# An attention-and-experts kernel on one core: another interleaving of two token batches, and six small edits on VectorE

## The chip, the cores and the metric

One core of a Trainium2 chip runs the program. The metric is the device time of one execution, in microseconds (us). The engines' names are those of the profile: PE is TensorE, DVE VectorE, ACT ScalarE, POOL GpSimd, SP the queue that issues the large DMAs.

## The reference

The input is x of shape (4, 512, 256), with 8 heads of 32 channels. It is cut here to the lines that matter.

```python
q, k, v = (short_conv_silu(x @ W, c) for W, c in ((Wq, cq), (Wk, ck), (Wv, cv)))   # 4 taps along time
q, k = l2norm(q), l2norm(k); beta = sigmoid(x @ Wb)
def step(S, inp):                                   # delta rule, over 512 tokens
    u = b_[..., None] * (v_ - einsum('bhk,bhkv->bhv', k_, S))
    S = S + einsum('bhk,bhv->bhkv', k_, u)
    return S, einsum('bhk,bhkv->bhv', q_, S)
o = o * rsqrt(mean(o * o) + 1e-5) * norm_w
x = layernorm(x + o @ Wo)
probs = softmax(x @ Wr); topk_w, topk_idx = top_k(probs, 2); topk_w /= sum(topk_w)
h = silu(x @ Wg[e]) * (x @ Wu[e])                   # 8 experts, 176 columns each
x = layernorm(x + sum_e combine[e] * (h @ Wd[e]))
```

## The kernel before

All matrices stay in SBUF. The four batches run one after the other, and each engine has its own program, written out by hand, with waits on semaphores. The body of batch b does the rest of the attention of batch b, the preparation of batch b+1 (projections, convolution, norms) and the experts of batch b-1. Batch 0 has no experts beside it. The body of batch 3 prepares nothing. After it come the experts of batch 3 alone.

The experts of a batch are 39 steps, n = 0 to 38, with n = 8t + e for token tile t and expert e. On PE a step is `experts(m, n)`: six products of 352 columns into one of two PSUM banks, and at some n a turning (three or four 128x128 transposes of the gated product h, `TRANSPOSE_AT`) and a down chunk (six or eight matmuls with Wd, `DOWN_AT`). On ACT a step reads the bank (silu, and a scaled copy called uc). On DVE every second step multiplies the two into h, and at e = 6 it takes a finished tile out of `py` and takes its statistics. PE may start step n only when ACT has read step n-2.

The body goes through these stages.

1. **Inversion.** DVE inverts a 32x32 triangular matrix for each of 16 chunks and 8 heads, all at once. Small blocks are done at the end of the body before (`invert_small`, `invert_level`, `halves_of_8`). The last doubling is `invert_large`, and its result is the transpose at L1043, which PE's next stage waits for (`TT_done`). Beside it run expert steps 2 to 15: on PE one after the other, on DVE in the places given by `AT_STAGE`, so many steps at each call of `step()` inside `invert_large`.
2. **Solve.** PE does three rounds of 32x32 products over all chunks (L339), and between them the seven projections of batch b+1 (in body 3: expert steps 16 to 22).
3. **Recurrence.** The state goes through 15 chunks. In hop c, PE multiplies (L339, 8 small products), DVE adds (L1094), and PE may go on with hop c+1. DVE prepares batch b+1 between its adds (`prepare(b + 1, c)`). In bodies 1 and 2 expert steps 16 to 23 stand in hops 6 to 13, each with all its parts; on DVE a step stands in the hop after and ahead of `prepare`.
4. **Outputs.** PE multiplies with the states in two halves (hg = 0, 1). DVE adds them into `otok`, ACT squares all 1024 columns (L634), DVE sums them (L1145), takes roots and normalises. PE goes on with expert steps and the Gram matrices of b+1, and then the output projection (L475).
5. **Layer norm and routing.** DVE adds the residual in four tiles (L1163), then takes four `bn_stats` (L1174) and normalises. PE transposes the result (L482) and computes the router's logits. DVE routes: maximum, ACT's exponential, sum, reciprocal, product, ranks by comparison, weights `cw` (L1200 to L1232). PE's expert steps 0 and 1 run at once; step 2 needs ACT's uc of step 0, which needs `cw`.

Of the kernel before, what the change touches and what calls it, by code (L numbers as in the profile page):

```python
# [29 lines left out]
ALU = mybir.AluOpType  # L30
# [6 lines left out]
HG, HL = 2, 4  # L37
# [18 lines left out]
DVE_PREPARE, DVE_INVERT, DVE_MIX, DVE_OUT = 10, 42, 63, 16  # L56
# [17 lines left out]
def build(nc, x, wq, wk, wv, wb, cq, ck, cv, norm_w, wo, wr, wg, wu, wd, out):  # L74
# [9 lines left out]
    with ctx:  # L84
# [100 lines left out]
        def due(table, n):  # L185
# [21 lines left out]
            otok_done sqo_done on_done of_done wo_ready x1_done pm_done down_done x2_done  # L207
# [120 lines left out]
        def _(pe):  # L328
# [109 lines left out]
            def recurrence(b, step, prepares):  # L438
                pe.wait_ge(s["mt_done"], b + 1)
                pe.wait_ge(s["qe_done"], 4 * b + 1)  # L440
                pe.wait_ge(s["pu_done"], 4 * b + 1)
                for c in range(1, NC - 1):
# [70 lines left out]
            def experts(m, n):  # L513
                t, e = divmod(n, E)
                if t < TT:
# [5 lines left out]
                    last.then_inc(s["gu_ready"], 1)  # L521
                if due(TRANSPOSE_AT, n):
                    transposes(m, *due(TRANSPOSE_AT, n))
                if due(DOWN_AT, n):
                    down(m, *due(DOWN_AT, n))

# [34 lines left out]
        def _(act):  # L561
# [111 lines left out]
            def body(b, prepares, step):  # L673
# [18 lines left out]
                first = after_recurrence(prepares)  # L692
                steps(step, first, first + 1)
                normalise_o(b)
# [84 lines left out]
        def _(dve):  # L779
# [191 lines left out]
            def invert_level(b, size, step):  # L971
                pairs = C // (2 * size)
                for half in range(2):
# [11 lines left out]
                    for k in range(pairs):  # L985
                        lo, mid, end = 2 * k * size, (2 * k + 1) * size, (2 * k + 2) * size
                        o3 = Y3(k, size) if half == 0 else X3[:, mid:end, lo:mid]
                        own_i(dve.tensor_reduce(o3, cube(prod, k * size ** 3, size, size, size), AX.X, ALU.add))
# [93 lines left out]
            def recurrence(b, step, prepares):  # L1082
# [4 lines left out]
                for c in range(NC - 1):  # L1087
# [46 lines left out]
            def take_output(b):  # L1134
                for hg in range(HG):
# [3 lines left out]
                    dve.tensor_tensor(blocks(otok)[:, gs, :], pa[:, 2 + hg, :].rearrange("p (c n) -> p c n", n=C), PU[:, gs, :], ALU.add).then_inc(s["otok_done"], 1)  # L1139

            def roots(b):


                dve.wait_ge(s["sqo_done"], b + 1)
                own(dve.tensor_reduce(so, blocks(sqo), AX.X, ALU.add))  # L1145
# [13 lines left out]
            def add_x(b):  # L1159
                dve.wait_ge(s["ld_res"], 16 * (b + 1))  # L1160
                for t in range(TT):
                    dve.wait_ge(s["wo_ready"], TT * b + t + 1)
                    ins = dve.tensor_tensor(x1[:, t, :], pa[:, t, 0:D], xres[:, t, :], ALU.add)  # L1163
                    if t == TT - 1:
                        ins.then_inc(s["x1_done"], 1)
                    else:
                        own(ins)

            def layer_norm(b):

                own.wait()
                dve.wait_ge(s["x1_done"], b + 1)
                for t in range(TT):
                    own(dve.bn_stats(stats[:, 2 * TT + t, :], x1[:, t, :]))  # L1174
# [208 lines left out]
```

## Time and profile before

| | us |
|---|---|
| median of 3 runs | 589.3 (589.07 to 593.31) |
| the profiled execution | 590.17 |
| its span in the trace | 588.4 |
| PE busy | 437.2 (74%) |
| DVE busy | 395.6 (67%) |
| ACT busy | 214.9 (37%) |
| mean granted clock of PE | 0.848 |

A granted clock of 1.00 in a row is 2.4 GHz and 0.50 is 1.2 GHz. An idle time in square brackets behind a row is the engine's idle time ahead of it, with what ended it. Rows of one instruction have start and duration; neighbours on one engine overlap a little, so the distance between starts is what an instruction costs its engine.

### The profile page before, as it was taken

To read this page: it belongs to the slowest core of one execution; us is meant where nothing else is said; L and a number is where in the kernel's file an instruction comes from. 1 tells how busy PE (TensorE), PEld (TensorE's weight loads), DVE (VectorE), ACT (ScalarE), POOL (GpSimd) and SP (SyncE) were. 2 spreads that over 40 slices of the span, in tenths; PEclk is the share of its full clock that TensorE was granted. 3 is DMA by queue.
4 is the path that set the end of the run, shared out by engine and by line. 5 is a ranking of instruction groups with operands and counts; after the bars stand their busy time and mean duration, and the time that the engine had idled before them with its cause. 6 is when DMAs were issued, how large, how long until landed. Compare 5 with 4: busy or idle time off the path is not lost.

```text
span 588.4 us, 17705 instructions
## 1 busy us (share of the span) xinstructions
PE 437.2 (74%) x7928; PEld 384.3 (65%) x7928; DVE 395.6 (67%) x900; ACT 214.9 (37%) x489; POOL 41.1 (7%) x44
## 2 busy tenths in 40 slices
PE   4514078337498886899597959898797978879993
PEld 3314066226397765788596748797796857779993
DVE  3897976877988366968879576698684334662223
ACT  3802224601154255332352364242442423244441
POOL 2401002201000022000000040010000000000000
PEclk9955579756789796999887988999697999969998
DMA  9140000010000001100000101000002000000001
GB/s 269 36 135 4 0 3 3 12 63 4 0 0 1 4 3 37 38 4 2 0 1 1 41 2 37 3 2 2 0 1 74 4 2 4 1 12 25 1 1 36
DMA packets 14827, 12.82 MB, mean 22 GB/s; under 512 B 2080, under 2 KB 14752, under 8 KB 14752
## 3 DMA queue, kind: packets, MB, share of 16 engines
q1 hardware_dynamic: 13200, 11.67, 6.3%
q8 instruction: 62, 1.02, 0.7%
q10 hardware_dynamic: 1552, 0.03, 0.2%
q14 instruction: 13, 0.11, 0.1%
HBM read 9.60 MB, written 2.10 MB: 20 GB/s over the span
## 4 chain that ended last, share of the span: by engine, by line
PE 56%; DVE 32%; issue 6%; ACT 5%; DMA 1%; ACTq 0%; DVEq 0%
PE pa L339 16%; PE py L510 10%; PE pg L331 9%; PE pg L333 7%; PE pg L332 7%; DVE big L245 3%; PE ph L500 3%; DVE tok L909 2%; PE pa L475 2%; DVE h L1244 2%; DVE systems L1040 1%; DVE flipped L1043 1%; ACT v_prods L576 1%; DVE systems L1094 1%; DVE ss L881 1%
## 5 line engine op out<-in xcount | busy, mean ns | idle before, releaser
L331 PE MATMUL pg<-gu_hi,x2T_hi 128*128 128x352 f32 x256 | 99.6, 389 | 10.8 <-ACT uc L656 10.8
L332 PE MATMUL pg<-gu_lo,x2T_hi 128*128 128x352 f32 x256 | 88.3, 345 | 0.0
L333 PE MATMUL pg<-gu_hi,x2T_lo 128*128 128x352 f32 x256 | 88.2, 344 | 0.0
L653 ACT ACTIVATE sg<-pg 128x176 f32<-128x176 f32 x128 | 40.6, 317 | 125.3 <-PE pg L333 125.2
L510 PE MATMUL py<-wd_all,hT 128*128 128x256 f32 x352 | 86.2, 389 | 0.0
L1244 DVE TENSOR_TENSOR h<-sg,uc 128x352 f32<-128x352 f32 x64 | 35.3, 553 | 63.5 <-ACT uc L656 63.5
L510 PEld LDWEIGHTS py<-wd_all,hT 128*128 128x128 f32 x352 | 67.2, 197 | 8.0 <-issue 0.2
L331 PEld LDWEIGHTS pg<-gu_hi,x2T_hi 128*128 128x128 f32 x256 | 52.7, 206 | 15.0 <-ACT uc L656 12.2
L656 ACT ACTIVATE uc<-pg,cw 128x176 f32<-128x176 f32 x128 | 51.6, 403 | 8.5 <-DVE cw L1232 8.5
L332 PEld LDWEIGHTS pg<-gu_lo,x2T_hi 128*128 128x128 f32 x256 | 53.0, 207 | 0.6
L333 PEld LDWEIGHTS pg<-gu_hi,x2T_lo 128*128 128x128 f32 x256 | 52.7, 206 | 0.0
L339 PE MATMUL pa<-R,flipped 32*32 32x64 f32 x1024 | 22.5, 261 | 32.5 <-DVE flipped L1043 32.5
L339 PE MATMUL pa<-systems,zb 32*32 32x32 f32 x896 | 20.6, 213 | 34.2 <-DVE systems L1094 27.5
L339 PEld LDWEIGHTS pa<-R,flipped 32*32 32x32 f32 x1024 | 21.0, 137 | 35.1 <-issue 35.1
L339 PEld LDWEIGHTS pa<-systems,zb 32*32 32x32 f32 x896 | 14.1, 119 | 44.6 <-DVE systems L1094 31.2
L741 POOL TENSOR_TENSOR y<-y,v_prods 128x511 f32<-128x511 f32 (+2 forms) x24 | 27.6, 1150 | 211.9 <-ACT v_prods L576 210.6
L868 DVE SCALAR_TENSOR_TENSOR y<-pg,taps,y 128x511 f32<-128x511 f32 (+2 forms) x36 | 26.9, 748 | 22.2 <-ACT y L570 21.4
L339 PEld LDWEIGHTS pa<-R,tok 32*32 32x32 f32 x2048 | 30.0, 105 | 9.6 <-issue 9.6
L339 PE MATMUL pa<-R,tok 32*32 32x64 f32 x2048 | 33.7, 215 | 2.4 <-issue 2.3
L664 ACT ACTIVATE hT<-ph 128x512 f32<-128x512 f32 (+1 forms) x48 | 27.1, 564 | 20.5 <-PE ph L500 20.5
L500 PE MATMUL ph<-ident,h 128*128 128x128 f32 x176 | 27.2, 273 | 4.0 <-ACT hT L664 3.0
L617 ACT ACTIVATE R<-pa 128x512 f32<-128x512 f32 x16 | 9.6, 598 | 48.6 <-PE pa L339 48.6
(199 smaller groups left out, 757.1 us busy)
## 6 DMA issues: line engine op xcount, KB each, us to landing
y<-in_L_attn_hidden_states SPq DMA_DIRECT2D x8, 512.0 KB, 3.8
out_x<-x SPq DMA_DIRECT2D x4, 512.0 KB, 2.9
wd_all<-in_L_ffn_Wd SPq DMA_DIRECT2D x1, 1408.0 KB, 7.7
h<-in_L_ffn_Wg SPq DMA_DIRECT2D x2, 176.0 KB, 5.2
h<-in_L_ffn_Wu SPq DMA_DIRECT2D x2, 176.0 KB, 5.3
sg<-in_L_ffn_Wg SPq DMA_DIRECT2D x2, 176.0 KB, 5.4
sg<-in_L_ffn_Wu SPq DMA_DIRECT2D x2, 176.0 KB, 5.2
uc<-in_L_ffn_Wg SPq DMA_DIRECT2D x2, 176.0 KB, 5.5
```

The costliest lines, as they stand in the source:

```text
L331: pe.matmul(dst, a_hi, b_hi, start=first, stop=False)
L332: pe.matmul(dst, a_hi, b_lo, start=False, stop=False)
L333: return pe.matmul(dst, a_lo, b_hi, start=False, stop=last)
L339: ins = pe.matmul(dst[rows], left[rows, g * C:g * C + C], right[rows], start=True, stop=True)
L500: last = pe.transpose(ph[:, (f - f0) * P:(f - f0 + 1) * P], h[:, f * P:(f + 1) * P], ident[:])
L510: last = pe.matmul(py[:, 0:D], hT[:, at, f - f0, :], wd_all[:, f, :], start=f == 0, stop=f == FT - 1)
L653: act.activation(sg[:, n % HELD, :], pg[e % 2][:, 0:I], ACT.Silu)
L656: act.activation(uc[:, n % HELD, :], pg[e % 2][:, I:2 * I], ACT.Copy, scale=cw[:, m % 2, t, e:e + 1]).then_inc(s["gated"], 1)
L664: act.activation(hT[:, k % 2, 0:f1 - f0, :], ph[:, 0:(f1 - f0) * P].rearrange("p (f n) -> p f n", n=P), ACT.Copy).then_inc(s["hT_done"], 1)
L741: pool.tensor_tensor(at, at, v_product(b, hg, shift)[:, 0:T - shift], ALU.add).then_inc(s["v_added"], 1)
L868: ins = dve.scalar_tensor_tensor(at, proj_bank(b, TILES.index((j, hg)))[:, 0:T - shift], taps[:, j, hg, TAPS - 1 - shift:TAPS - shift], at ...
L1244: dve.tensor_tensor(h[:, (e - 1) * I:(e + 1) * I], g2, u2, ALU.mult).then_inc(s["h_done"], 1)
```

## The change

It keeps the tiling and the amount of PE work. It does this:

- `AT_STAGE`: the expert steps on DVE are placed later within the inversion. None stands ahead of its first operation, and two (14 and 15) now stand behind the transpose that sets `TT_done`.
- The recurrence of bodies 1 and 2: `STEP_AT` puts steps 16 to 23 at hops 1, 3, 4, 5, 8, 9, 11 and 12. `PARTS_AT` puts the down chunks on PE into hops 2, 7 and 10 and one turning into hop 6. PE's wait for the projections' banks moves from hop 3 to hop 1. On DVE `prepare` now stands ahead of the step. ACT's squares of k, q and v move between the steps.
- The squares of o are done for each half, and the sum too; the first half's stand between the two halves' additions.
- `bn_stats` of each tile stands right behind the tile's addition.
- `route` leaves out the softmax's sum, reciprocal and product (they cancel when the two weights are normalised), compares logits, and waits for the exponential only behind the ranks.
- `invert_level` sums the four products of its first half in one reduction instead of four.

```diff
-DVE_PREPARE, DVE_INVERT, DVE_MIX, DVE_OUT = 10, 42, 63, 16
+DVE_PREPARE, DVE_INVERT, DVE_MIX, DVE_OUT = 10, 39, 62, 16
...
-        AT_STAGE = [2, 2, 2, 2, 2, 1, 1, 2]
+        AT_STAGE = [0, 2, 0, 2, 2, 2, 2, 2, 2]
...
+        STEP_AT = {1: 16, 3: 17, 4: 18, 5: 19, 8: 20, 9: 21, 11: 22, 12: 23}
+        PARTS_AT = {1: ["products"], 2: ["down"], 3: ["products", "turn"], 4: ["products"], 5: ["products"], 6: ["turn"], 7: ["down"],
+                    8: ["products"], 9: ["products"], 10: ["down"], 11: ["products", "turn"], 12: ["products"]}
...
             if prepares:
-                return SOLVE + c - 6 if 6 <= c < NC - 2 else None
+                return STEP_AT.get(c)
...
-                    if prepares and c == 3:
+                    if prepares and c == 1:
                         pe.wait_ge(s["proj_free"], 5 * (b + 2))
                         pe.wait_ge(s["v_products"], HG * (b + 2))
-                    if step and expert_at(c, prepares):
+                    if step and prepares:
+                        n = expert_at(c, prepares) or n
+                        for part in PARTS_AT.get(c, []):
+                            PARTS[part](b - 1, n)
+                    elif step and expert_at(c, prepares):
                         step(expert_at(c, prepares))
...
-            def normalise_o(b):
-                act.wait_ge(s["otok_done"], HG * (b + 1))
-                act.activation(sqo, otok, ACT.Square).then_inc(s["sqo_done"], 1)
+            def square_o(b, part):
+                act.wait_ge(s["otok_done"], HG * b + part + 1)
+                n = slice(part * T, (part + 1) * T)
+                act.activation(sqo[:, n], otok[:, n], ACT.Square).then_inc(s["sqo_done"], 1)
...
-                    square(b + 1, 0)
-                    square(b + 1, 1)
-                    silu(b + 1, 2)
-                    square(b + 1, 2)
                 for c in range(1, NC - 1):
                     if step and expert_at(c, prepares):
                         step(expert_at(c, prepares))
+                    if prepares and c == 1:
+                        square(b + 1, 0)
+                    if prepares and c == 3:
+                        square(b + 1, 1)
+                        silu(b + 1, 2)
+                    if prepares and c == 5:
+                        square(b + 1, 2)
...
+                    if half == 0:
+                        own_i(dve.tensor_reduce(Y[:, 0:pairs * size * size], prod[:, 0:pairs * size ** 3].rearrange("p (n j) -> p n j", j=size), AX.X, ALU.add))
...
+                    if prepares:
+                        prepare(b + 1, c)
                     if step and expert_at(c - 1, prepares):
                         step(expert_at(c - 1, prepares))
-                    if prepares:
-                        prepare(b + 1, c)
...
+                    dve.wait_ge(s["sqo_done"], HG * b + hg + 1)
+                    own(dve.tensor_reduce(so[:, gs], blocks(sqo)[:, gs, :], AX.X, ALU.add))
...
+                    own(dve.tensor_tensor(x1[:, t, :], pa[:, t, 0:D], xres[:, t, :], ALU.add))
+                    own.wait()
+                    own(dve.bn_stats(stats[:, 2 * TT + t, :], x1[:, t, :]))
...
-                dve.wait_ge(s["exp_done"], b + 1)
-                own(dve.tensor_reduce(row[:, 1, :], pr[:], AX.X, ALU.add))
-                own.wait()
-                own(dve.reciprocal(row[:, 2, :], row[:, 1, :]))
-                own.wait()
-                own(dve.tensor_tensor(pr[:], pr[:], row[:, 2, :].unsqueeze(2).broadcast_to(k3), ALU.mult))
-                own.wait()
-
-                mine, other = pr[:].unsqueeze(3).broadcast_to(k4), pr[:].unsqueeze(2).broadcast_to(k4)
+                mine, other = lg2[:].unsqueeze(3).broadcast_to(k4), lg2[:].unsqueeze(2).broadcast_to(k4)
...
+                dve.wait_ge(s["exp_done"], b + 1)
                 own(dve.scalar_tensor_tensor(rank[:], rank[:], TOP - 0.5, pr[:], ALU.is_lt, ALU.mult))
...
                 invert_large(b, within_inversion)
                 assert own_i.n == DVE_INVERT, own_i.n
+                within_inversion()
                 take_solved(b, step, prepares)
```

## Rows read from the trace of the kernel before

**Rows 1.** The page's first part: busy us, share of the span, instructions.

```profile
PE 437.2 (74%) x7928; PEld 384.3 (65%) x7928; DVE 395.6 (67%) x900; ACT 214.9 (37%) x489; POOL 41.1 (7%) x44
```

**Rows 2.** Who waited for whom: total us, times, longest us.

```profile
PE pa L339 <- DVE flipped L1043: 32.5, 4, 20.2
...
PE pa L339 <- DVE systems L1094: 31.8, 37, 2.3
```

**Rows 3.** Timeline of PE: expert step 2, and the solve of body 2.

```profile
293.05 0.66 PE L331 MATMUL pg<-gu_hi,x2T_hi 128*128 128x352 f32 x1 [4.75 <-ACT uc L656]
...
319.21 3.63 PE L339 MATMUL pa<-R,flipped 32*32 32x64 f32 x128 [4.10 <-DVE flipped L1043]
...
325.16 1.99 PE L339 MATMUL pa<-R,flipped 32*32 32x64 f32 x128
```

**Rows 4.** Timeline of DVE: the inversion beside steps 3 to 15, body 2.

```profile
294.02 1.29 DVE L853 TENSOR_TENSOR xT_lo<-pa,xT_hi 128x512 fp32r<-128x512 f32 x2
297.63 0.53 DVE L1244 TENSOR_TENSOR h<-sg,uc 128x352 f32<-128x352 f32 x1 [2.31 <-ACT uc L656]
...
315.95 0.41 DVE L1248 TENSOR_TENSOR x<-py,x 128x256 f32<-128x256 f32 x1
316.40 0.43 DVE L1250 BATCH_NORM_STATS2 stats<-x 128x6 f32<-128x256 f32 x1
...
317.17 1.90 DVE L1043 STREAM_TRANSPOSE flipped<-systems 128x1024 f32<-128x1024 f32 x1
```

**Rows 5.** Timeline of ACT: uc of expert step 13, same stage.

```profile
311.77 0.40 ACT L656 ACTIVATE uc<-pg,cw 128x176 f32<-128x176 f32 x1
```

**Rows 6.** Busy by stretch, all engines: inversion, recurrence, and the stage behind it.

```profile
298.07:319.07 21.00, 17.05 (x104) 16.07 (x102) 19.26 (x22) 9.25 (x28) 0.00 (x0) 0.97 0.00 1
221.50:249.00 27.50, 22.11 (x310) 18.11 (x313) 22.41 (x52) 12.69 (x29) 3.45 (x3) 0.81 0.13 40
249.00:281.00 32.00, 30.52 (x641) 27.36 (x641) 23.17 (x77) 9.35 (x23) 2.36 (x1) 1.00 0.01 3
```

In Rows 6 the columns are the stretch and its length, busy us and instructions of PE, PEld, DVE, ACT and POOL, PE's granted clock, the DMA share and GB/s.

**Rows 7.** PE alone by stretches of 1 us: length, busy, granted clock, DMA.

```profile
222.00:223.00 1.00, 0.35 (x16) 0.57 0.00 0
...
232.00:233.00 1.00, 1.00 (x20) 0.81 0.56 160
```

**Rows 8.** The same, solve of body 2.

```profile
317.00:318.00 1.00, 0.00 (x0) 0.86 0.00 0
...
324.00:325.00 1.00, 1.00 (x4) 0.73 1.00 351
```

**Rows 9.** Timeline of PE: hops 1, 9, 10 and 11, body 1.

```profile
221.49 0.33 PE L339 MATMUL pa<-systems,zb 32*32 32x32 f32 x16 [2.22 <-DVE systems L1089]
...
237.77 1.89 PE L510 MATMUL py<-wd_all,hT 128*128 128x256 f32 x8
239.60 0.33 PE L339 MATMUL pa<-systems,zb 32*32 32x32 f32 x16
...
241.03 0.33 PE L339 MATMUL pa<-systems,zb 32*32 32x32 f32 x16
```

**Rows 10.** Timeline of DVE: an operation on 1024 columns, hop 14's add, body 1.

```profile
238.37 1.21 DVE L319 TENSOR_TENSOR tok<-tok,rs 128x1024 f32<-128x1024 f32 x1
...
248.63 0.18 DVE L1094 TENSOR_TENSOR systems<-pa,big 128x64 f32<-128x64 f32 x1
```

**Rows 11.** Timeline of DVE: routing in body 1, from the shifted logits to the first comparison.

```profile
288.39 0.19 DVE L1204 TENSOR_TENSOR routing<-lg,routing 128x32 f32<-128x32 f32 x1
...
289.54 0.42 DVE L1217 TENSOR_TENSOR routing<-routing 128x256 f32<-128x256 f32 x1
```

**Rows 12.** Timeline of PE: a turning behind the outputs, body 3.

```profile
501.96 0.63 PE L500 MATMUL ph<-ident,h 128*128 128x128 f32 x4 [1.01 <-DVE h L1244]
```

**Rows 13.** Timeline of DVE, body 0: the residual's addition and its statistics.

```profile
149.32 1.41 DVE L1163 TENSOR_TENSOR y<-pa,y 128x256 f32<-128x256 f32 x4
150.83 1.41 DVE L1174 BATCH_NORM_STATS2 stats<-y 128x6 f32<-128x256 f32 x4
```

More of the change, by code:

```diff
@@ L206, in build @@
             mm3_done qe_done pu_done mt_done qet_done s_done rec_done o_ready
-            otok_done sqo_done on_done of_done wo_ready x1_done pm_done down_done x2_done
+            otok_done sqo_done on_done of_done wo_ready pm_done down_done x2_done
             x2T_ready x2T_hi_done x2T_lo_done lg_ready lm_done exp_done cw_done
@@ L441, in recurrence @@
                 pe.wait_ge(s["pu_done"], 4 * b + 1)
+                n = None
                 for c in range(1, NC - 1):
@@ L511, in down, with products @@
                 last.then_inc(s["down_done"], 1)
-            def experts(m, n):
+            def products(m, n):
                 t, e = divmod(n, E)
@@ L521, in experts, with turn, down_products @@
                     last.then_inc(s["gu_ready"], 1)
+            def turn(m, n):
                 if due(TRANSPOSE_AT, n):
                     transposes(m, *due(TRANSPOSE_AT, n))
+            def down_products(m, n):
                 if due(DOWN_AT, n):
                     down(m, *due(DOWN_AT, n))
+            PARTS = {"products": products, "turn": turn, "down": down_products}
+            def experts(m, n):
+                for part in ("products", "turn", "down"):
+                    PARTS[part](m, n)
             def body(b, prepares, step):
@@ L691, in body @@
                         step(expert_at(c, prepares))
+                    if prepares and c == 1:
[5 more added lines that the diff above has]
+                        square(b + 1, 2)
                 first = after_recurrence(prepares)
+                square_o(b, 0)
                 steps(step, first, first + 1)
-                normalise_o(b)
+                square_o(b, 1)
                 steps(step, first + 1, first + 3)
@@ L984, in invert_level @@
                     own_i.wait()
[L985 to L988, printed above, removed]
+                    if half == 0:
+                        own_i(dve.tensor_reduce(Y[:, 0:pairs * size * size], prod[:, 0:pairs * size ** 3].rearrange("p (n j) -> p n j", j=size), AX.X, ALU.add))
+                    else:
+                        for k in range(pairs):
+                            lo, mid, end = 2 * k * size, (2 * k + 1) * size, (2 * k + 2) * size
+                            own_i(dve.tensor_reduce(X3[:, mid:end, lo:mid], cube(prod, k * size ** 3, size, size, size), AX.X, ALU.add))
             def halves_of_8(b):
@@ L1139, in take_output @@
                     dve.tensor_tensor(blocks(otok)[:, gs, :], pa[:, 2 + hg, :].rearrange("p (c n) -> p c n", n=C), PU[:, gs, :], ALU.add).then_inc(s["otok_done"], 1)
+                    dve.wait_ge(s["sqo_done"], HG * b + hg + 1)
+                    own(dve.tensor_reduce(so[:, gs], blocks(sqo)[:, gs, :], AX.X, ALU.add))
             def roots(b):
-                dve.wait_ge(s["sqo_done"], b + 1)
-                own(dve.tensor_reduce(so, blocks(sqo), AX.X, ALU.add))
                 own.wait()
@@ L1162, in add_x @@
                     dve.wait_ge(s["wo_ready"], TT * b + t + 1)
[L1163 to L1167, printed above, removed]
+                    own(dve.tensor_tensor(x1[:, t, :], pa[:, t, 0:D], xres[:, t, :], ALU.add))
+                    own.wait()
+                    own(dve.bn_stats(stats[:, 2 * TT + t, :], x1[:, t, :]))
             def layer_norm(b):
-                own.wait()
-                dve.wait_ge(s["x1_done"], b + 1)
-                for t in range(TT):
-                    own(dve.bn_stats(stats[:, 2 * TT + t, :], x1[:, t, :]))
                 own.wait()
@@ L1207, in route @@
                 k3, k4 = (P, TT, E), (P, TT, E, E)
-                dve.wait_ge(s["exp_done"], b + 1)
-                own(dve.tensor_reduce(row[:, 1, :], pr[:], AX.X, ALU.add))
-                own.wait()
-                own(dve.reciprocal(row[:, 2, :], row[:, 1, :]))
-                own.wait()
-                own(dve.tensor_tensor(pr[:], pr[:], row[:, 2, :].unsqueeze(2).broadcast_to(k3), ALU.mult))
-                own.wait()
-                mine, other = pr[:].unsqueeze(3).broadcast_to(k4), pr[:].unsqueeze(2).broadcast_to(k4)
+                mine, other = lg2[:].unsqueeze(3).broadcast_to(k4), lg2[:].unsqueeze(2).broadcast_to(k4)
                 own(dve.tensor_tensor(pair, other, mine, ALU.is_gt))
```

## The prediction

> **What bounds the kernel now.** I read the page's shares first: PE is busy 74% and DVE 67% [rows 1], so neither alone sets the span, and what counts is where they wait for each other. The list of waits gives the places [rows 2]: PE waits 32.5 us in four waits for L1043 (20.2 of it in body 0, where nothing stands beside the inversion, so about 4.1 in each of bodies 1 to 3), and 31.8 us in 37 waits for the recurrence's adds (L1094). The timeline of PE in body 2 shows the shape [rows 3]: 4.75 us of idleness ahead of expert step 2, which is for the routing weights; then expert steps without a gap; then 4.10 us of idleness ahead of the solve. The body's period is 126 us.
>
> Three stages matter. **The inversion's stage** ends by DVE: PE has finished step 15 at 315.1 and DVE's transpose ends at 319.07. But DVE was idle for 2.31 us at the start of that stage, waiting for expert step 3 [rows 4]. **The recurrence** is mixed: 27.5 us, in which PE is busy 22.11 (10 us of them at the low clock, below) and DVE 22.41 [rows 6]. **The stage behind it** is PE's: 30.52 of 32.00 us busy at a granted clock of 1.00 [rows 6]. There a shorter DVE chain buys nothing in bodies 1 and 2.
>
> **The inversion's order (AT_STAGE).** The work of DVE from its first operation at 298.07 to the end of the transpose is 19.26 us busy [rows 6]. It holds six products h and one finished tile (L1248, L1250: 0.79 us between starts [rows 4]). After the change six h (3 to 13) and not the tile stand ahead of the transpose: 19.3 - 0.8 = 18.5 us. It can begin when the last split of x ends (294.02 + 1.29 = 295.3 [rows 4]), as nothing is waited for there. Does an h then wait? Step 13's uc ends at 311.77 + 0.40 = 312.2 [rows 5]; DVE would reach that h 2.2 us (itself and the transpose) before 295.3 + 18.5 = 313.8, at 311.6, so it waits 0.6 us, and the transpose ends at 314.4, against PE's own end at 315.1. The other h are reached later than their uc. So PE becomes the one that is late, and the wait of 4.1 us is gone; in body 1 the same sum gives 3.9. What DVE put off (tile, h of step 15, and in bodies 2 and 3 the output norm of 4 us) now stands ahead of its taking of the first projection. PE needs that at about 8.7 us into its solve; DVE is ready at some 5.8. No cost, but 2.9 us of cover is all there is.
>
> **The clock behind it.** In the wait ahead of the solve the granted clock falls to 0.50 (within 317 to 318), and is back only within 324 to 325 [rows 8]. The first 128 small products take 3.63 us there and the next 128 take 1.99 [rows 3]; with the projection between, 5.95 us from 319.21 to 325.16 would be 3.5. Without the wait nothing makes the clock fall. I take -2.45 in bodies 1 and 2 and -2.7 in body 3, where a down chunk lies in the slow part too.
>
> **Routing.** The first comparison starts at 289.54, 1.15 us behind the subtraction [rows 11]. It will stand 0.1 us behind it: -1.05. ACT's exponential and table load end before the ranks do. PE waits for exactly this chain (4.75 us [rows 3]), so it is worth 1.05 in bodies 1, 2 and 3. Behind body 0 PE is idle only 0.36 us there, so 0.35.
>
> **The recurrence.** I replayed the hops of body 1. Hop 1 starts when it does now (221.49, behind 2.22 us of idleness [rows 9]). At full clock an empty hop costs PE 0.26 us to issue and 0.4 to DVE's add; a hop with one product costs 1.43 (239.60 to 241.03), with a down chunk of eight 2.1 (from 237.77 to 239.60 it is 1.83 for the chunk [rows 9]). An operation of DVE on 1024 columns costs 1.15 between starts [rows 10]. DVE has 22.4 us of work, plus the h of step 23, which moves ahead of the last add (0.4). Its idle times would be: 0.25 at hop 2; 1.05 at hop 3, behind the down chunk of hop 2; 0.55 at hop 4, behind product and turning; 0.85 at hop 7, where the sum of v waits for ACT's square, which can start only after hop 6's transpose and takes 1.4; some 0.3 more. Sum 25.8 against 27.5: **-1.7 at full clock**. Not one of the eight steps fills hops 13 and 14.
>
> The clock may take that back, twice. Early: it falls at about 222.5 in the trace, after the 2.22 us of idleness, and returns within 232 to 233 [rows 7]. The new product in hop 1 comes too late to fill that idleness, so I expect the fall again, and a return some 5 us into the denser hops; the down chunk and two products at half speed cost PE 2.5 us, of which DVE's idle time hides 0.8: +1.7. Late: after hop 12 PE has only two blocks of 0.33 us in 3.5 us. After the end of step 15 (315.1) a stretch of idleness brought the clock down within 3 us [rows 8], so I expect it down when the outputs start, and they and step 24 are PE's own stage: 5.3 us at half speed, +2.65. Both ends of this cost are open: -1.7 (no fall) to +5 (the hops run slowly throughout). I take +1.0 for recurrence and outputs together, since the late fall is the likelier of the two.
>
> The Trainium skill (TensorE: Matmul & The Clock Gate, section What's actually happening) says that the slow clock is the default and that activity releases it. By that rule alone, spreading the same matmuls over more hops speaks against this change, and more filled hops speak for it; its section on oscillation describes bursts between waits that start slowly every time. By that the outcome would be rival (a).
>
> **The squares of o.** Half of ACT's square (0.5) and half of the sum (0.55) leave the chain. In bodies 1 and 2 PE's own work covers it. In body 0 DVE then waits 0.9 us for the Gram matrices anyway, so nothing. In body 3 PE waits 1.01 us for an h behind this chain [rows 12]: -1.0.
>
> **Statistics behind each addition.** In bodies 1 to 3 this ends 1 us sooner, under PE's own down chunks, where PE is late by 0.3 already: nothing. In body 0 all four tiles are there, and the pairs now wait for each other: four additions and four statistics start 0.35 us apart [rows 13], a dependent pair 0.45 [rows 4]. 4 x (0.45 + 0.34) = 3.15 against 2.95: +0.2. The Trainium skill (VectorE: DVE Perf Modes, section The DRAIN you can't avoid) says that a semaphore between two DVE operations costs nothing, since the pipe is emptied anyway; by it this would be 0. The two rows disagree with it by 0.1 us a pair, and I go by them.
>
> **One reduction for four** saves about 0.25 us, on the path only in the set-up and in body 0: -0.5. The moved squares of k, q and v are costed in the hops; the residual's load waits for the third of them, and is needed 40 us later. No DMA moves otherwise, and POOL's work is the same.
>
> **Sum.** Set-up and body 0: -0.5 + 0.2 = -0.3. Body 1: -0.35 - 3.9 - 2.45 + 1.0 = -5.7. Body 2: -1.05 - 4.1 - 2.45 + 1.0 = -6.6. Body 3: -1.05 - 4.1 - 2.7 - 1.0 = -8.9. Tail: -1.05. Together -22.5. The profiled execution is 590.17, so 567.7; the median stands 0.9 below it: **566.8**.
>
> **The rivals.**
> (a) *The low clock holds through the hops*: the +5 and the late 2.65 in both bodies, in place of +1.0: 13.3 us more, 580. For it: in the trace it takes over 5 us of unbroken work to bring it back, and the new hops have breaks. Against: body 3's recurrence runs at full clock with half its time idle.
> (b) *The inversion's wait only shrinks*: an h or a turning is late and 2 us of the wait remain, enough to lose the clock again. 3 x (2 + 2.45) = 13.4: 580. For it: the margin of DVE over PE is 0.7 us. Against: the wait is at the end of a chain whose every operation is known.
> (c) *Slower than before*: the clock is down when the outputs start and isn't granted for the PE-bound 32 us behind them. Each microsecond of work there costs up to one more. Over 10 us the two bodies lose 20 on top of (a): 600. It decides from about 4 us a body on top of (a). No row shows low clock in such dense work for over 6 us.
> (d) *The change doesn't do what it says*: PE comes to the solve earlier but there waits for DVE, which is 1 to 1.5 us later relative to it, in the later projections and the first hop; then only routing (3.5), the squares (1.0) and 0.3 remain: 585.
> (e) *No fall of the clock at all*: -1.7 in place of +1.0, twice: 561.
>
> **Chances.** The forecast with its spread (562 to 573) 0.56, (a) 0.12, (b) 0.12, (e) 0.10, (d) 0.06, (c) 0.04. The range of 8 in 10 takes in (e), (a) and (b): 559 to 581. What this kernel's measurement can tell from no change is about 1% (6 us). Faster by more 0.88, within it 0.08, slower 0.04: (d) gives most of the middle, (c) and a worse (a) the last.
>
> **What would show it.** Right: PE's idle time ahead of the solve under 0.5 us and its first 128 products at 2 us in bodies 1 to 3; 3.7 us in place of 4.75 ahead of step 2; a recurrence of 25 to 29 us with a granted clock around 0.8; a slow stretch at the outputs. Wrong: a wait for L1043 of over 1 us, a wait of PE for L857 or L868 in the solve, or a clock of 0.50 through the hops. The sum would be most wrong if the clock fell at another place, since 7.6 of its 22.5 us are clock.

## The result and the profile after

The changed kernel takes 572.15 us (median of 4 runs, 571.16 to 572.33) beside 589.18 us for the kernel before (4 runs, 586.75 to 593.31): a ratio of 0.970, 95% interval 0.964 to 0.976, 17 us less. The profiled execution of the changed kernel has a span of 570.6 us, beside 588.4.

The two profiles are best compared stage by stage. The table is made from the timelines: for each body the time at which PE starts expert step 2, the solve, the recurrence, the outputs, the output projection and the first expert step of the next round, and the lengths between them.

```
us            step 2>solve  solve  recurrence  outputs  proj>router  router>step 0  step 0>step 2
body 1 before    24.32      28.58    27.47      21.89      12.60         1.81          7.79
body 1 after     20.20      26.28    27.42      23.83      12.61         1.80          6.75
body 2 before    26.16      28.14    27.69      21.27      12.60         2.59          7.02
body 2 after     21.65      25.85    27.39      23.35      12.61         1.80          6.76
body 3 before    26.54      28.54    14.70      15.10      12.60         1.81          5.31
body 3 after     21.64      26.48    16.79      14.41      12.60         2.75          4.27
```

Start to step 2 of body 0: 168.59 before, 170.24 after. From step 2 behind body 3 to the end: 65.28 before, 63.12 after. From step 2 to step 2 bodies 1, 2 and 3 are 5.57, 6.06 and 5.66 us shorter. 1.65 - 5.57 - 6.06 - 5.66 - 2.16 = -17.8, the difference of the spans.

The page's first and fourth part. They answer to [rows 1], and all but PE's clock and waits is as it was.

```profile
PE 435.2 (76%) x7928; PEld 380.6 (67%) x7928; DVE 393.1 (69%) x880; ACT 215.2 (38%) x493; POOL 41.2 (7%) x44
...
PE 61%; DVE 28%; issue 5%; ACT 4%; DMA 1%; ACTq 0%; DVEq 0%
```

PE's waits (total us, times, longest). L1069 and L1120 are L1043 and L1094 of [rows 2].

```profile
PE pa L343 <- DVE systems L1120: 32.2, 35, 2.3
PE pa L343 <- DVE flipped L1069: 20.3, 1, 20.3
```

Three of the four waits for the inversion are gone; what is left is body 0's. The waits for the recurrence's adds have not moved. The timeline of PE at step 2 and at the solve of body 2 [rows 3]:

```profile
289.13 0.43 PE L335 MATMUL pg<-gu_hi,x2T_hi 128*128 128x352 f32 x1 [2.14 <-ACT uc L676]
...
310.78 1.99 PE L343 MATMUL pa<-R,flipped 32*32 32x64 f32 x128
...
314.29 1.99 PE L343 MATMUL pa<-R,flipped 32*32 32x64 f32 x128
```

and of DVE in the same stage [rows 4]:

```profile
308.00 0.53 DVE L1257 TENSOR_TENSOR h<-sg,uc 128x352 f32<-128x352 f32 x1 [0.57 <-ACT uc L676]
308.45 2.06 DVE L1069 STREAM_TRANSPOSE flipped<-systems 128x1024 f32<-128x1024 f32 x1
310.35 0.41 DVE L1261 TENSOR_TENSOR x<-py,x 128x256 f32<-128x256 f32 x1
```

DVE waits 0.57 us for step 13's uc, as the replay had it (0.6), ends the transpose at 310.51, and puts the finished tile behind it. PE arrives at 310.78 and has nothing to wait for; its clock is 1.00 and both groups of 128 products take 1.99. The margin is 0.3 us, where the replay had 0.7.

Where the clock is low, in stretches of 1 us of PE alone (length, busy, granted clock, DMA): the start of body 1's recurrence, its end and outputs, and body 3's recurrence.

```profile
218.00:219.00 1.00, 1.00 (x19) 0.50 0.00 0
...
221.00:222.00 1.00, 1.00 (x17) 0.82 0.00 0
240.00:241.00 1.00, 0.80 (x20) 1.00 0.00 0
242.00:243.00 1.00, 0.44 (x16) 0.50 0.00 0
...
248.00:249.00 1.00, 1.00 (x5) 0.67 0.00 0
...
461.00:462.00 1.00, 0.65 (x32) 0.50 0.00 0
...
467.00:468.00 1.00, 1.00 (x5) 0.94 0.00 0
```

The timeline of PE beside it: the down chunk of hop 2, hop 14's block, and the first group of the outputs with the down chunk behind it.

```profile
218.63 3.32 PE L519 MATMUL py<-wd_all,hT 128*128 128x256 f32 x8
...
242.35 0.44 PE L343 MATMUL pa<-systems,zb 32*32 32x32 f32 x16 [1.56 <-DVE systems L1120]
244.14 1.93 PE L343 MATMUL pa<-systems,flipped 32*32 32x32 f32 x128 [1.35 <-DVE systems L1120]
...
247.93 2.25 PE L519 MATMUL py<-wd_all,hT 128*128 128x256 f32 x8
```

The down chunk in hop 2 takes 3.32 us where [rows 9] has 1.89. The early fall is shorter than before (218 to 222 against 222 to 233), with full hops behind it; the late fall is new.

Such stretches, from the end of body 0 on, show where the clock was under 1.00. The list of these falls for nine of the kernels, in bodies 1 to 3 (us from the span's start, to about 1 us), is what most of the experiments are read by:

```
before   191-199 222-233 290-298 317-325 348-359 409-424 444-451 519-530
after    218-222 241-249 282-287 289-293 337-341 361-369 402-406 409-413 460-468 501-509
e1       215-227 277-285 332-343 359-363 396-401 403-407 454-462 495-503
e2       217-228 279-287 337-345 402-409 456-467 470-478 508-512
e5       218-222 279-287 402-410 457-468 470-478 501-509
e7       215-219 236-243 280-284 287-291 335-339 355-363 399-411 458-465 498-506
e9       276-281
e10      217-221 244-248 281-286 288-293 336-340 360-368 401-405 408-412 459-467 500-508
e11      195-199 222-233 283-291 317-322 345-356 406-421 440-448 474-482 515-523
```

### The profile page after: what moved, and what is told of

Its sections match the earlier page's. It is cut to its first block, busy times and chain, and to the rows that moved or that the text cites. A ratio compares the mean times of both kernels' runs of the same rounds, so it can differ in the third digit from the quotient of the medians.

```text
span 570.6 us, 17689 instructions
## 1 busy us (share of the span) xinstructions
PE 435.2 (76%) x7928; PEld 380.6 (67%) x7928; DVE 393.1 (69%) x880; ACT 215.2 (38%) x493; POOL 41.2 (7%) x44
## 4 chain that ended last, share of the span: by engine, by line
PE 61%; DVE 28%; issue 5%; ACT 4%; DMA 1%; ACTq 0%; DVEq 0%
PE pa L343 15%; PE py L519 13%; PE pg L335 9%; PE pg L337 8%; PE pg L336 8%; PE ph L509 3%; DVE y L892 2%; DVE big L249 2%; PE pa L484 2%; DVE tok L933 2%; DVE ss L905 2%; DVE systems L1120 1%; DMA taps<-in_L_attn_conv_v 1%; DVE h L1257 1%; ACT y L589 1%
## 5 line engine op out<-in xcount | busy, mean ns | idle before, releaser
L519 PE MATMUL py<-wd_all,hT 128*128 128x256 f32 x352 | 87.4, 393 | 0.0
L892 DVE SCALAR_TENSOR_TENSOR y<-pg,taps,y 128x511 f32<-128x511 f32 (+2 forms) x36 | 26.9, 748 | 20.8 <-ACT y L589 20.0
L684 ACT ACTIVATE hT<-ph 128x512 f32<-128x512 f32 (+1 forms) x48 | 27.1, 564 | 19.7 <-PE ph L509 19.5
L343 PE MATMUL pa<-R,flipped 32*32 32x64 f32 x1024 | 17.5, 226 | 20.3 <-DVE flipped L1069 20.3
L343 PEld LDWEIGHTS pa<-R,flipped 32*32 32x32 f32 x1024 | 16.3, 112 | 22.8 <-issue 22.8
L509 PEld LDWEIGHTS ph<-ident,h 128*128 128x128 f32 x176 | 21.5, 140 | 5.9 <-ACT hT L684 3.9
```

What stands on the lines that cost most here:

```text
L343: ins = pe.matmul(dst[rows], left[rows, g * C:g * C + C], right[rows], start=True, stop=True)
L509: last = pe.transpose(ph[:, (f - f0) * P:(f - f0 + 1) * P], h[:, f * P:(f + 1) * P], ident[:])
L519: last = pe.matmul(py[:, 0:D], hT[:, at, f - f0, :], wd_all[:, f, :], start=f == 0, stop=f == FT - 1)
L684: act.activation(hT[:, k % 2, 0:f1 - f0, :], ph[:, 0:(f1 - f0) * P].rearrange("p (f n) -> p f n", n=P), ACT.Copy).then_inc(s["hT_done"], 1)
L892: ins = dve.scalar_tensor_tensor(at, proj_bank(b, TILES.index((j, hg)))[:, 0:T - shift], taps[:, j, hg, TAPS - 1 - shift:TAPS - shift], at ...
```

## Experiments

Theory A in the expectations is that each fall of the clock comes from TensorE's idleness just ahead of it, so that a stage's cost can be read and mended in place; the rival is stated with each run. All times are medians; the ratio is to the kernel before on the same chip, which took 588.16 us (e1 to e4), 587.93 us (e5 to e8) and 588.47 us (e9 to e12). The changed kernel was not run beside them. So a difference of 2 or 3 us to its 572.15 us is not established by the medians, as the intervals of the two ratios then overlap; what such runs show, they show by their stages.

**e1: the recurrence's schedule put back.**

```
-                return STEP_AT.get(c)
+                return SOLVE + c - 6 if 6 <= c < NC - 2 else None
...
-                        for part in PARTS_AT.get(c, []):
-                            PARTS[part](b - 1, n)
+                        step(expert_at(c, prepares))
```

> The changed kernel with the recurrence as it was: steps 16 to 23 in hops 6 to 13, ACT's squares ahead of them. Theory A (the spread of the steps loses, since in the trace of the changed kernel the recurrences of bodies 1 and 2 are 0.05 and 0.3 us shorter but the outputs behind them 1.9 and 2.1 us longer, at the low clock): 572.2 - 3.6 = 568.5. Theory B (the spread is worth its place, the lost time is a matter of where the clock's falls happen to lie): 572 to 575. Outputs to output projection should be back at 21.9 us in A.

568.22 us, ratio 0.966 (0.962 to 0.969). Recurrence and outputs of body 1 take 27.47 + 21.47, of body 2 27.13 + 22.90, beside 27.42 + 23.83 and 27.39 + 23.35 with the spread. By the medians the spread costs some 4 us (572.15 against 568.22, an interval that overlaps; e3 and e4 below settle it). In these stages it is 2.3 and 0.7. The profiled execution also reaches step 2 of body 0 1.5 us sooner, where no expert step stands. With the old schedule the early fall is long again (215 to 227), but the outputs of body 1 start at full clock.

**e2: only the order of the inversion, in the kernel before.**

```
-        AT_STAGE = [2, 2, 2, 2, 2, 1, 1, 2]
+        AT_STAGE = [0, 2, 0, 2, 2, 2, 2, 2, 2]
...
                 invert_large(b, within_inversion)
+                within_inversion()
```

> The kernel before with the new AT_STAGE and the call behind the transpose, nothing else. Theory A (the wait of 4.1 us and the low clock of the solve, 2.3 us, in three bodies, are all this edit's): 589.2 - 19.3 = 570. Theory B (the inversion's stage needs the routing trim to come in time): 575 or more, with over 1 us left of the wait for the transpose.

573.8 us, ratio 0.976 (0.973 to 0.978): 14.4 less. Step 2 to solve takes 20.86, 20.84 and 21.89, the solve 25.97, 25.92 and 27.24: that alone is -13.4 and -6.1. But the recurrence of body 3, which no edit touches, takes 19.12 in place of 14.70, under two falls of the clock in its 19 us. The local gain is all there; a quarter is given back, most of it (4.4 us) by falls where there was none.

**e3: the opposite, all of the change but the order.**

```
-        AT_STAGE = [0, 2, 0, 2, 2, 2, 2, 2, 2]
+        AT_STAGE = [2, 2, 2, 2, 2, 1, 1, 2]
...
-                within_inversion()
```

> The changed kernel with the old AT_STAGE: trims and spread recurrence alone. Theory A: 572.2 + 19.3 = 591.5, slower than the kernel before or the same. Theory B (the three parts overlap, the recurrence's gain shows only without the order): 585.

589.12 us (12 runs), ratio 1.000 (0.998 to 1.003). Without the list there is no gain: what the trims give, the spread takes (e4). The trace has the old picture again: the solve of body 2 starts with

```profile
320.61 3.63 PE L343 MATMUL pa<-R,flipped 32*32 32x64 f32 x128 [4.10 <-DVE flipped L1069]
```

**e4: the trims alone** (routing, squares, statistics, reduction; the order and the recurrence of before).

```
-        AT_STAGE = [0, 2, 0, 2, 2, 2, 2, 2, 2]
+        AT_STAGE = [2, 2, 2, 2, 2, 1, 1, 2]
...
-                return STEP_AT.get(c)
+                return SOLVE + c - 6 if 6 <= c < NC - 2 else None
```

(in the changed kernel, with the rest of e1's and e3's edits)

> Only the trims: routing, squares and sums in halves, statistics behind each addition, one reduction for four. Theory A (1.05 us of routing in three bodies, 0.35 in body 0, 0.7 of squares in body 3, 0.3 elsewhere): 589.2 - 4.5 = 584.7. Theory B (PE's step 2 comes earlier, but the inversion's end on DVE still sets the solve, so part is lost): 587.

584.57 us, ratio 0.992 (0.990 to 0.995): 3.6 less than the kernel before on the same chip. With e3, on the same chip too, this gives the price of the spread, and here the intervals lie apart: 589.12 - 584.57 = 4.5, beside 3.9 from e1. And the order a third time: e1 against e4, -16.4.

**e5: the late idleness filled.** Eight and six matmuls of 352 columns, whose result nobody reads, stand behind hops 13 and 14.

```
+                        if c >= NC - 3:
+                            fill(b - 1, {NC - 3: 8, NC - 2: 6}[c], ...)
...
+            def fill(m, n, turned):
+                pe.wait_ge(s["hT_done"], turned)
+                for i in range(n):
+                    pe.matmul(ph[:, 0:2 * I], x2T_hi[:, m % 2, 0, 0:P], gu_hi[:, 0, i % E, :], start=True, stop=True)
```

> The changed kernel with idle matmuls (8 and 6 products of 352 columns into a free bank, about 1.3 and 1.0 us) in hops 13 and 14 of bodies 1 and 2, which nobody reads. Theory A (the outputs are slow only because PE idles in the last two hops and the clock falls): both outputs stages go from 23.6 to 21.7 us, 572.2 - 3.8 = 568.4, though PE has more work. Theory B (the outputs are slow for another reason, such as the new squares between the halves): 572 to 573.

The timeline of PE at the end of body 1's recurrence:

```profile
241.18 1.56 PE L551 MATMUL ph<-gu_hi,x2T_hi 128*128 128x352 f32 x8
242.81 0.33 PE L343 MATMUL pa<-systems,zb 32*32 32x32 f32 x16
243.06 1.24 PE L551 MATMUL ph<-gu_hi,x2T_hi 128*128 128x352 f32 x6
244.59 1.28 PE L343 MATMUL pa<-systems,flipped 32*32 32x32 f32 x128 [0.29 <-DVE systems L1127]
```

The first group of outputs takes 1.28 in place of 1.93, the outputs 21.90 and 21.81 in place of 23.83 and 23.35, and the falls at 241 and 361 are gone. So the idleness of hops 13 and 14 is what brings the clock down there. The whole kernel, though, takes 571.53, ratio 0.971 (0.966 to 0.975). In body 3 the recurrence takes 19.16 (16.79), as the clock falls twice in it, as in e2. The solve takes 28.32 (26.48), but not by the clock, which is 1.00 all through it: PE stands still in it three times, for 2.1 us in all (once for 0.7 in the changed kernel), and e9 shows what these stops are.

**e6: the idleness around routing filled**, with e5's `fill`.

```
+                if b >= 2:
+                    fill(b - 1, 16, ...)
                 steps(step, EARLY, SOLVE)
...
+                if step:
+                    fill(b - 1, 7, ...)
                 router(b)
...
+            fill(B - 1, 12, ...)
             for n in range(EARLY, STEPS):
```

> The changed kernel with idle matmuls in two waits of PE around the routing: 7 ahead of the router (1.1 of 1.6 us) and 16 or 12 ahead of expert step 2 (2.6 or 2.0 us). Theory A (the clock that falls in these waits costs some 2 us behind each of three of them): 572.2 - 6 = 566. Theory B (the wait for the weights absorbs what the clock costs, or the added matmuls delay step 2): 571 to 574.

570.6 us, ratio 0.970 (0.966 to 0.974), the same ratio as the changed kernel's. Again a local gain (step 2 to solve of body 3 20.12 in place of 21.64). And again body 3's recurrence takes 18.29, with the clock down for 10 of them, and its solve 29.09, at a clock of 1.00, with two stops of 2.5 us in all.

**e7: steps 22 and 23 one hop later.**

```
-        STEP_AT = {..., 9: 21, 11: 22, 12: 23}
+        STEP_AT = {..., 9: 21, 12: 22, 13: 23}
```

(PARTS_AT likewise.)

> The changed kernel with steps 22 and 23 one hop later (12 and 13), so that only hop 14 is empty; no added work. Theory A: no fall of the clock at the outputs, and step 23's h leaves the last add: 572.2 - 3.8 - 0.8 = 567.6, about the time of the old places. Theory B (one empty hop and the thin hops 10 to 12 are enough for the fall): 571 to 572.

568.96 us, ratio 0.965 (0.960 to 0.970), 3.2 less than the changed kernel, which the overlapping intervals do not establish. The outputs take 21.23 and 21.98, but the recurrence 28.68 and 28.98: with hop 11 empty the clock falls some 5 us earlier, inside the hops, and is back when the outputs start:

```profile
235.00:236.00 1.00, 0.00 (x0) 1.00 0.09 32
237.00:238.00 1.00, 0.54 (x17) 0.50 0.00 0
```

In these two stages that saves 1.3 us in body 1 and nothing in body 2 (50.96 against 50.74). The fall is moved, not removed. The rest of the 3.2 lies elsewhere: this profiled execution reaches step 2 of body 0 1.9 us sooner.

**e8: e7 with the fillers of e6, and eleven more ahead of hop 1.**

> e7's places with e6's idle matmuls and 11 more (1.8 of 2.4 us) ahead of hop 1. Theory A (each fall of the clock is from the idleness ahead of it and they add): 567.6 - 6 - 3 = 558.6. Theory B (where one fall is avoided another comes later, or the filled waits are no longer waits): 565 or more.

565.45 us (561.1 to 569.9), ratio 0.961 (0.956 to 0.966), the fastest measured, level with e9. Its profiled execution was the slowest of the six (569.9 us) and is not read. Its runs go with the clock they were granted: the fastest, 561.1 us, had a mean of 0.905, and one of 568.17 us had 0.874.

**e9: fillers at every idle place of bodies 1 to 3.** e5's and e6's, eleven ahead of hop 1, and in body 3:

```
+                    elif step:
+                        for i in range(3 if c == 1 else 1):
+                            fill(b - 1, 1, ...)
+                        pe.matmul(ph[:, 0:I], x2T_hi[:, (b - 1) % 2, 0, 0:P], gu_hi[:, 0, 0, 0:I], start=True, stop=True)
```

> The changed kernel, with idle matmuls added on TensorE (their result is read by nobody) wherever it had been seen to idle in bodies 1 to 3: eight and six in the last two hops, eleven ahead of the recurrence's second chunk, seven ahead of the router, sixteen and twelve ahead of step 2, and one of 352 and one of 176 columns in each hop of body 3 that holds no expert step. Theory A (each fall of the granted clock comes from TensorE's idle time just before it, and what is saved in one body is lost in the next only because the next still has idle time): no fall is left in bodies 1 to 3, the outputs of bodies 1 and 2 take 21.3 to 21.9 us where the changed kernel had 23.8 and 23.4, body 3's recurrence takes 14.7 to 15.5 where it had 16.8, and the time is 572 - 3.5 - 1.8 = 566 or less, down to 562 with the recurrences at 25.6. Theory B (falls come whatever TensorE does in between, and an avoided one comes later): outputs as above, but body 3 still takes 17 to 19 us, and the time is 568 to 573.

565.97 us, ratio 0.963 (0.959 to 0.968). Of ten falls in bodies 1 to 3 one is left, at 276 to 281. Theory A holds for the clock: busy PE, no fall, in body 3 too. The stages of body 3 with their clock (columns as in [rows 6]: recurrence, outputs):

```profile
450.20:466.10 15.90, 14.72 (x283) 11.47 (x284) 4.95 (x17) 3.09 (x9) 0.00 (x0) 1.00 0.01 2
466.10:482.30 16.20, 12.86 (x313) 11.70 (x314) 8.74 (x20) 5.10 (x14) 0.00 (x0) 1.00 0.02 4
```

For the time it held less well: body 1 is as foreseen (recurrence 26.05, outputs 21.39), but body 2's outputs take 24.02 and body 3's 16.24 at full clock, and its recurrence 15.83. The timeline shows why for the outputs: PE stands still, mostly in the middle of a group of equal small products, and for no semaphore (`issue`: it waited for nothing that the profile shows).

```profile
323.08 0.29 PE L343 MATMUL pa<-R,tok 32*32 32x64 f32 x2 [1.03 <-issue]
...
366.26 1.98 PE L343 MATMUL pa<-right,tok 32*32 32x64 f32 x125 [0.69 <-issue]
...
469.37 0.25 PE L343 MATMUL pa<-systems,flipped 32*32 32x32 f32 x5 [2.07 <-issue]
```

In body 2's outputs three such stops (0.69, 0.80 and 1.08) make up the 2.6 us above 21.4. Stops of 0.5 us or more sum to 6.9 us behind body 0 in e9, 2.1 in the changed kernel and 1.2 in the kernel before. So e9 pays some 5 us of its clock's gain there, and 1.1 us in body 3's hops, where the fillers stand ahead of each block (15.83 beside 14.70 without fall or fillers).

What PE waits for in them can be read from the traces. The page counts the packets of the DMA queue that brings instructions, e9's first:

```profile
q8 instruction: 63, 1.03, 0.8%
...
q8 instruction: 62, 1.02, 0.8%
```

A packet is 16 KB. The changed kernel has 62 of them for PE's 15,989 instructions in the trace (7928 matmuls, as many weight loads, 133 of its sequencer), which is one packet for some 256. In the 13 traces read (all but e8's) there are 26 stops of this kind behind body 0, and each has the same two marks. The number of PE's instructions ahead of it, divided by 256, leaves 193 or 194. And it ends 1.2 to 1.6 us after such a packet has landed. The stop of 2.07 us that ends at 469.37, for instance, has its packet landing at 467.96. No two packets stand closer than 3.2 us. A group of 128 small products is 256 instructions and takes 1.3 to 2.0 us at full clock. So PE stands at the boundary of a packet and waits for the next part of its own program. That is read from 26 places that agree; no run was made that changes the packets.

**e10 and e11: only a delay.** Two memsets of DVE ahead of the inversion of body 0, in the changed kernel (e10) and in the kernel before (e11). They clear two tiles that are written anew before they are read.

```
                 own.begin(b)
+                if b is FIRST:
+                    dve.memset(hT[:], 0.0)
+                    dve.memset(scratch[:], 0.0)
```

> The changed kernel, with two memsets of VectorE (1024 columns, and the routing's scratch) ahead of the inversion of body 0: nothing but a delay of some 1.7 us there, and every instruction behind it is as it was. Theory A (where the clock falls is set by what TensorE does in the stretch ahead): every stage of bodies 1 to 3 stays within 0.3 us, body 3's recurrence at 16.8, and the time is 572.2 + 1.7 = 573.9, give or take 0.5. Theory B (the falls depend on where the work stands in time too): the stages of bodies 1 to 3 move by 1 to 3 us each, body 3's recurrence reads 14.7 or 18 to 19, and the time is 2 to 5 us from 573.9, on either side.

> The kernel before with the same two memsets of VectorE ahead of the inversion of body 0. Theory A: 589.2 + 1.7 = 590.9, with body 3's recurrence at 14.7 as in the trace of the kernel before. Theory B: body 3's recurrence takes 16 to 19 us, as in all seven other kernels looked at, and the time is 592 to 595, or other stages give it back.

e10: 570.57 us (569.03 to 573.98), ratio 0.970 (0.966 to 0.975). In the list its falls are those of the changed kernel, 1 us sooner throughout and one shorter (244-248), and body 3's recurrence is 16.89. The expected +1.7 is not there: the solve of body 0 starts 1.55 us later, but bodies 0, 1 and 3 give more than that back, body 1 by outputs of 22.69 in place of 23.83.

e11: 590.27 us (12 runs), ratio 1.003 (0.999 to 1.006): 1.8 us more, about the delay, though not clear of noise. But the stages differ from the trace of before: the solve of body 1 takes 27.16 (28.58), step 2 to solve of body 2 24.33 (26.16), and body 3's recurrence 16.88 (14.70), with a fall at 474 to 482 where there was none, and the tail is 2.14 shorter.

```profile
474.00:475.00 1.00, 1.00 (x22) 0.92 0.00 0
476.00:477.00 1.00, 0.44 (x16) 0.50 0.00 0
481.00:482.00 1.00, 1.00 (x4) 0.66 0.00 0
```

So body 3's recurrence at 14.70 is not a property of the kernel before: the same instructions get a fall in it when nothing but two memsets, some 400 us earlier, was added. Whether the delay moved it or chance between executions did is open, as one execution of each was profiled; 23 runs of the kernel before on this chip lie between 582.6 and 592.1 us, at mean granted clocks from 0.841 to 0.866. Neither theory holds alone: idleness decides where there can be a fall (e5, e9), and which of the half-idle places gets one is not settled by the program alone.

**e12: the routing edit alone, in the kernel before.**

```
-                own(dve.tensor_reduce(row[:, 1, :], pr[:], AX.X, ALU.add))
...
-                mine, other = pr[:]...
+                mine, other = lg2[:]...
...
+                dve.wait_ge(s["exp_done"], b + 1)
                 own(dve.scalar_tensor_tensor(rank[:], rank[:], TOP - 0.5, pr[:], ALU.is_lt, ALU.mult))
```

> The kernel before with the edit of the routing alone: pairs compared on the logits, ahead of the exponentials, and no sum, reciprocal and product to normalize them first. If the four routings all stand on the path, by 1.05 us in bodies 1 to 3 and the tail, less 0.3 where body 0's is covered: -3.5 to -4.2, 585.2 +- 0.7. Rival (what follows the routing waits for something else, so only the tail and one body gain): 587.

585.15 us (12 runs), ratio 0.994 (0.992 to 0.997): 3.3 less than the kernel before, as the four chains on the path make it. The interval is 1.6 to 5 us, so the rival's 587 lies only just outside.

## Why the prediction was right where it was, and where not

The forecast was 566.8 us and the measurement 572.15. In spans it is -22.5 against -17.8, and the steps of the sum compare so:

```
                                   foreseen   measured
set-up and body 0, with routing      -0.65      +1.65
body 1: inversion's wait             -3.9       -4.12
        solve's clock                -2.45      -2.30
        recurrence and outputs       +1.0       +1.89
        routing                      -1.05      -1.05
body 2: inversion's wait             -4.1       -4.51
        solve's clock                -2.45      -2.29
        recurrence and outputs       +1.0       +1.78
        routing                      -1.05      -1.05
body 3: inversion's wait             -4.1       -4.90
        solve's clock                -2.7       -2.06
        recurrence                    0         +2.09
        squares (outputs)            -1.0       -0.69
        routing, router's clock      -1.05      -0.10
tail behind step 2                    0         -2.16
```

**The inversion's order and the clock behind it** were right: -20.2 measured, -19.7 foreseen. That the waits ahead of the solves were worth 1.6 times their own length, because the clock fell in it, could be read in the trace of before. Not all of it is the wait: step 2 to solve is 13.5 us shorter in the three bodies, the waits that are gone were 12.3, and the lists of falls differ there too. Body 3's solve gained 2.06 and not 2.7 because a stop of 0.66 us came into it, at full clock. e2 and e3 confirm 14 to 17 us for the order in the whole kernel.

**Routing** was right (e12), though not its picture: the idle time ahead of step 2 is 2.14, 3.28 and 0.41 us behind bodies 1 to 3, not 3.7. It was 4.75, 3.15 and 2.51 before, so the one row of 4.75 did not stand for all three, and it shrinks where the products ahead of it run at half speed. From the router to step 2, bodies 1 and 2 save 1.05 us each.

**The recurrence** is the first step that failed, by size. The replay had -1.7 at full clock, +1.7 for the early fall and +2.65 for the late one. Measured: 27.42 and 27.39 us, next to no change (-1.7 + 1.7), and +1.94 and +2.08 in the outputs. All three mechanisms are where the text put them. e9, without a fall, takes 26.05 us for body 1's hops where the replay had 25.8, and e5 shows the late fall by taking it away; but their sum is 2.65, and "I take +1.0" shaded it towards a case with no fall for which no row spoke. 1.7 of the 4.7 us are this. The right conclusion from the working would also have been a recommendation: the spread loses, as e3 against e4 shows by 4.5 us. Rival (a) did not come: the early fall ends within 4 us in the denser hops.

**Clock where nothing was edited** is the second, and the larger in body 3: +2.09 in a recurrence whose program is the same, and +0.94 ahead of step 0. The prediction argued that body 3's recurrence "runs at full clock with half its time idle" and took that for a property of such work. It was so in that one execution, and e11 has it otherwise. Of the twelve other profiles that are read here ten have 16.3 to 19.2 us with a fall in it, the changed kernel's among them, and e9 has 15.8 with fillers and no fall; only e12 has 14.70 again. In the tail the opposite happens (-2.16): before, the fall of 519 to 530 lies mostly behind step 2 (523.12), and now that of 501 to 509 lies mostly ahead of it (507.48), which is the +0.94 too. In body 0 it is +1.65, of which 1.2 is there when the first solve starts; over the kernels without a delay that start lies between 76.8 and 78.6. These three terms could only have been a spread of a few us in the range, not a term of the sum. Body 0's +1.65 and body 3's +3.0 against the tail's -2.16: that the errors partly cancel is luck, and the total is nearer to the forecast by it than its parts are.

**The small trims.** Set-up: a reduction for four with 0.45 us between starts in place of 0.64, 0.2 saved. Body 0's statistics, the four pairs of [rows 13], now in turn:

```profile
150.92 0.41 DVE L1189 TENSOR_TENSOR y<-pa,y 128x256 f32<-128x256 f32 x1
151.36 0.43 DVE L1191 BATCH_NORM_STATS2 stats<-y 128x6 f32<-128x256 f32 x1
...
154.18 0.17 DVE L855 TENSOR_TENSOR mv<-stats 128x4 f32<-128x4 f32 x1
```

3.26 us for the four against 2.96: +0.3, where the text had +0.2 from rows and the Trainium skill (VectorE: DVE Perf Modes, section The DRAIN you can't avoid) would have it at nothing. The row decides. The squares: PE's wait of 1.01 us in body 3 [rows 12] is gone, and the outputs are 0.69 shorter, as the stop in them has grown from 1.21 to 1.49 us.

**The rivals.** (b) and (d), that the wait only shrinks or moves: no PE wait for L1069 is left in bodies 1 to 3, PE waits in no solve for L857 or L868 (L881 and L892 now), and e3 shows the order carries the gain. (c), long low clock in dense work: no low stretch in bodies 1 to 3 of the changed kernel is over 8 us. (e), no fall: e9 comes near it, and it needs work that computes nothing.

## What to carry to other kernels

Cost a wait on TensorE with what the granted clock does behind it: here three waits of 12.3 us in all were worth some 20 in their stages and 14 to 17 in the kernel, and one list that moved DVE's side work off the path carried it; the other edits about cancel. Spreading work evenly over a half-idle stage is no gain in itself: what counts is whether idleness is left right ahead of a stage that TensorE bounds, and a fall that is avoided in one place often turns up at the next half-idle one. A single trace's full clock over half-idle work is one draw, so put 2 to 5 us on either side for it, and judge such edits by medians of several runs and by stages. Before a longer stage is put down to the clock, read the clock in it: body 3's solve in e5 and e6 was 1.8 and 2.6 us longer at a clock of 1.00 throughout.

## What the runs showed of the hardware that was not expected

Nearly the same program gets other falls of the clock in another execution (e11, two memsets in body 0 apart), and the medians hide it: body 3's recurrence takes 14.70 or 16.88 us, while the kernel's time moves by 1.8 us, about the delay. The Trainium skill (TensorE: Matmul & The Clock Gate, section What's actually happening), by which the slow clock is the default and activity releases the throttle, agrees with e5 and e9 on what makes falls possible. That a fall avoided is followed by another later, as in e2 and e5, is seen only here, and in one profiled execution of each.

And a second limit shows, whatever the clock: PE's own program comes in packets of 16 KB, never less than 3.2 us apart. Where small products follow closely, PE stands still for 0.6 to 2.1 us at the boundary of a packet. In the kernel before this is 1.2 us behind body 0, and in body 0 three stops of 1.4 to 1.75 us, two of them at a granted clock of 0.50. In e9, with a full clock and more instructions, it is 6.9 us. That the packets are the cause is read from where and when the stops lie, not from a run that moves them.
